# Two fused graph networks: GpSimd's diagonal product ahead of the power, VectorE's scaling first and its residual additions in one row

**Trace summary.** One profiled execution on the slowest core, in us unless ns is written; L12 is line 12 of the kernel. 1 busy time (PEld: TensorE's weight loads), 2 busy tenths in 40 slices (PEclk: granted clock), 3 DMA queues, 4 the chain that ended last, 5 costly groups with the idle time before them and its releaser, 6 DMA issues.

```text
span 1768.8 us, 31350 instructions
## 1 busy us (share of the span) xinstructions
PE 1702.6 (96%) x9920; PEld 1614.7 (91%) x9920; DVE 1372.2 (78%) x3191; ACT 643.6 (36%) x1402; POOL 857.5 (48%) x916
## 2 busy tenths in 40 slices
PE   7999999999999999999499999999999999999994
PEld 6899999999999999998399999999999999999994
DVE  3766685867677576767578989889898897988977
ACT  4343343334334333433332433433333333233332
POOL 4354354535445453543254654555555554555543
PEclk9999999999999999999799999999999999999997
DMA  7112030211212021111300201102012120111101
GB/s 230 38 44 77 26 94 3 74 42 54 64 38 81 3 74 42 60 39 45 119 25 15 79 21 54 59 21 86 6 54 59 36 78 0 55 59 36 54 1 36
DMA packets 82106, 92.05 MB, mean 52 GB/s; under 512 B 28784, under 2 KB 75888, under 8 KB 82032
## 3 DMA queue, kind: packets, MB, share of 16 engines
q1 hardware_dynamic: 82032, 91.24, 16.5%
HBM read 66.06 MB, written 25.17 MB: 52 GB/s over the span
## 4 chain that ended last, share of the span: by engine, by line
PE 46%; DVE 3%; issue 1%; POOL 0%; ACT 0%; POOLq 0%; DVEq 0%; ACTq 0%
PE core_bank L992 32%; PE core_bank L1004 7%; PE core_u L964 3%; PE core_bank L954 2%; PE core_u L984 1%; PE core_u L973 1%; PE core_u L976 1%; DVE n_hb L1252 0%; DVE n_em L1261 0%; DVE n_st L1282 0%; DVE core_o L1293 0%; DVE core_o L1317 0%; DVE core_o L1304 0%; POOL n_hl L1142 0%; DVE core_o L1278 0%
## 5 line engine op out<-in xcount | busy, mean ns | idle before, releaser
L992 PE MATMUL core_bank<-core_w,n_ht 128*128 128x384 f32 x3456 | 622.3, 336 | 0.8 <-DVE n_hb L1252 0.8
L992 PEld LDWEIGHTS core_bank<-core_w,n_ht 128*128 128x128 f32 x3456 | 598.3, 188 | 1.5 <-DVE n_hb L1252 1.2
L330 PE MATMUL core_bank<-n_ht,core_w 128*128 128x512 f32 x1728 | 410.5, 394 | 11.1 <-DVE core_w L602 6.6
L330 PEld LDWEIGHTS core_bank<-n_ht,core_w 128*128 128x128 f32 x1728 | 327.2, 190 | 78.4 <-issue 6.1
L1142 POOL TENSOR_TENSOR n_hl<-n_hb,n_hl 128x384 fp32r<-128x384 f32 x256 | 260.4, 1038 | 134.4 <-ACT n_hl L1070 132.8
L1070 ACT ACTIVATE n_hl<-n_hb 128x384 fp32r<-128x384 f32 x256 | 127.9, 523 | 414.4 <-DVE n_hb L1252 414.4
L548 POOL TENSOR_TENSOR n_hl<-n_hb,n_hl 128x384 fp32r<-128x384 f32 x128 | 119.6, 945 | 214.9 <-ACT n_hl L440 214.9
L643 DVE TENSOR_TENSOR n_n<-core_bank,n_n 128x512 fp32r<-128x512 f32 x192 | 131.5, 687 | 116.5 <-ACT n_n L424 108.0
L353 PE MATMUL core_bank<-core_w,n_ht 128*128 128x384 f32 x1152 | 215.4, 337 | 0.0
L353 PEld LDWEIGHTS core_bank<-core_w,n_ht 128*128 128x128 f32 x1152 | 200.0, 188 | 2.5
L424 ACT ACTIVATE n_n<-core_bank 128x512 fp32r<-128x512 f32 x192 | 114.3, 596 | 239.3 <-PE core_bank L330 239.3
(11 more groups left out here) (117 smaller groups left out, 2205.6 us busy)
## 6 DMA issues: line engine op xcount, KB each, us to landing
n_f<-in_x_t SPq DMA_DIRECT2D x48, 256.0 KB, 4.1
core_x<-in_x SPq DMA_DIRECT2D x16, 768.0 KB, 4.6
x<-core_o SPq DMA_DIRECT2D x16, 768.0 KB, 3.8
core_x<-x SPq DMA_DIRECT2D x16, 768.0 KB, 4.4
out<-core_o SPq DMA_DIRECT2D x16, 768.0 KB, 4.0
n_xt<-x SPq DMA_DIRECT2D x15, 768.0 KB, 4.7
core_a<-in_adj SPq DMA_DIRECT2D x32, 64.0 KB, 3.0
n_at<-in_adj_t SPq DMA_DIRECT2D x32, 64.0 KB, 3.0
```

Of the source, the lines that this page charges most:

```text
L330: last = pe.matmul(ps[:, :], lhsT=W[l][side][a][:, k, c * P:(c + 1) * P], rhs=HT[g][b][:, k, :], start=(k == 0 and j == 0), stop=(k == KC ...
L992: last = pe.matmul(ps[:, 0:D], lhsT=HT[g][:, a, c, t * P:(t + 1) * P], rhs=W[l][m][b][:, c, :], start=(c == 0 and j == 0), stop=(c == KC - ...
```

**Starting point.**

- time, median of 3: 1769.51 us
- profiled execution, its own time / its span: 1770.5 / 1768.8 us
- busy: TensorE / VectorE / GpSimd / ScalarE: 96% / 78% / 48% / 36%
- second network's bias addition, VectorE L1252: 545 ns each
- scaling, VectorE L1304: 861 ns each, 128 times
- gain, VectorE L1293: 864 ns each, 128 times
- low part, GpSimd L1142: 1038 ns each, 256 times

**Task.**

```python
u = einsum('bid,bjd->bij', h, h) / temper
delta = softmax(u) * adjacency
attn = delta / (sum(delta) + 1e-10)
hl, hs, hr = h @ wl.T + b_l, h @ ws.T + b_s, h @ wr.T + b_r
ctx = (attn * upper) @ hl + diagonal(attn)[..., None] * hs + (attn * lower) @ hr
o = (ctx - mean) / sqrt(var + 1e-12) * g + beta
h = relu(o)                       # after two layers: layernorm(x + h)
```

**Modification.** GpSimd issues its diagonal product for the next instance at the end of this one, before the power of this one, and no longer at the start of the next, behind the power. VectorE scales the first two tiles before any bias addition, the other two behind the first one, and the four residual additions stand together behind the masking (`mask_exp`).

```diff
@@ GpSimd
             def body(it, first=False, last=False):
                 for k in range(INST):
                     l, g = divmod(k, PAIR)
+                    ahead = (it + (k == INST - 1), *following(k))
                     on = not (last and k == INST - 1)
-                    diagonal(it, l, g)
                     split_r(it, l, g, 0)
...
                         masks(it + (k == INST - 1), following(k)[1])
+                    if on:
+                        diagonal(*ahead)
                     deviation(it, l, g)
 
             masks(0, 0)
+            diagonal(0, 0, 0)
             body(0, first=True)
@@ VectorE
                     ended = {}
-                    add_bias(it, l, g, 0, (UPPER, LOWER))
                     if k or not first:
                         ended.update(scale(it, before, pl, pg, range(0, 2)))
-                    add_bias(it, l, g, 0, (SELF,))
+                    add_bias(it, l, g, 0, (UPPER,))
                     if k or not first:
                         ended.update(scale(it, before, pl, pg, range(2, GT)))
-                    add_bias(it, l, g, 1, (UPPER,))
+                    add_bias(it, l, g, 0, (LOWER, SELF))
+                    add_bias(it, l, g, 1)
+                    mask_exp(it, l, g)
                     if ended:
-                        residual(it, before, pg, range(0, 2), ended)
-                    add_bias(it, l, g, 1, (LOWER,))
-                    if ended:
-                        residual(it, before, pg, range(2, GT), ended)
-                    add_bias(it, l, g, 1, (SELF,))
-                    mask_exp(it, l, g)
+                        residual(it, before, pg, range(GT), ended)
                     add_bias(it, l, g, 2)
                     diagonal(it, l, g)
```

**Estimate beforehand.** TensorE was taken to set the pace in the second network. 7 x 1.5 = 10.5 us, about 1 us in the last instance, a little in the fourth instances, less some tenths: about 11 us saved, so 1758.5 us, range 1755.5 to 1763.5.

**Effect.** Change in run time: +0.56%.

The kernel after took 1779.32 us (median of 5 runs), the one before, timed beside it, 1769.51 us: a ratio of 1.0056, 95% interval 1.0044 to 1.0068. It is slower by 9.8 us, where 11 us less were forecast. The profiled spans are 1777.6 and 1768.8 us, so the 8.8 us between them are what the traces have to account for.

A forecast was written before the change was run, and what follows sets the result against it.

The forecast's parts named there:

- may rise beside GpSimd's splits by some tenths: VectorE's residual pair, 1.22 us before, may slow by some tenths of a us beside GpSimd's splits, eating part of the gain.
- The 1.0 us that VectorE was to gain: Every instance: gain operations fall from 3.24 to 2.20 us, so VectorE comes about 1.0 us earlier to every point behind them.
- the 1.5 us in the first instance: First instance of each step: third transpose held 0.8 us by VectorE's bias addition, seven times; cost about 1.5 us per step.
- The other side that the forecast named: Scaling first returns banks later; TensorE waits about 0.5 us in each of 32 instances, time about 1785 us; slower: chance 0.06.

**Why the prediction was wrong.**

The forecast was 1758.5 us, 11 us faster; the time became 1779.32 us, 9.8 us slower than 1769.51 us.

- **The main cause is the residual row behind the masking.** An instance is one layer on one group, four to a step. The row of four additions took 4.32 us in the first instance of a step, where the two pairs of the kernel before took 2.23 us (1.01 and 1.22). The masking sets off GpSimd's 2.56 us subtraction of P by way of ScalarE, and the fourth addition ran into it: 2.71 us for 0.54. All of that stands ahead of the bias addition that TensorE waits for, whose wait grew from 0.82 to 1.85 us. With the residuals alone put back the kernel took 1762.7 us, 16.6 us less than the whole change; with that subtraction cut to 32 of 1024 columns, and VectorE's order as in the change, 1756.2 us; with the residual row as the only edit of the kernel before, 1810.4 us.
- **The step that failed** is what the forecast took off its gain for the moved additions: that the residuals "may rise beside GpSimd's splits by some tenths". That term of the sum was mis-sized: the rise was 2.09 us. The forecast had looked for the splits of the projections, about 1 us each, and had not followed what the masking releases, although the row was moved right behind it. The Trainium skill (SBUF — State Buffer, "Who interferes with whom") says that a VectorE instruction with two SBUF inputs contends with a GpSimd instruction that reads SBUF; its section "Summary: rules for kernel authors" adds that the second to issue is blocked until the first has finished. The trace agrees for this pair: the held addition reads two SBUF tiles, started 0.27 us behind GpSimd's subtraction and ended at 1332.97 us, behind GpSimd's end at 1332.55 us. It does not hold for every pair: the power, a GpSimd operation on 4 columns, left the gain operations that began behind it at 0.55 us each, and here the measurement decides.
- **The 1.0 us that VectorE was to gain, once the diagonal product no longer ran beside its multiplications by the gain, did not reach every instance.** These did fall from 3.24 to 2.20 us. But in the first instance of a step, the one with the large wait, VectorE's loop turn stands behind the gain: the next operation began 3.63 us after the gain's start both before and after, and idle time grew from 0.39 to 1.43 us. With VectorE's loop written out the idle time went and the kernel took 1770.6 us for 1779.3. The idle time cost something only because the residual row had used up VectorE's reserve: with the subtraction shortened it was still 1.52 us, and TensorE did not wait. The Trainium skill (Runtime: NRT & Kernel Launch, "Instruction fetch mechanics") says that a branch to a target outside the window at hand makes the engine fetch instructions first; the runs show that the wait belongs to the loop, not what it is spent on.
- **The diagonal product's move was still worth most of what was forecast, by another road.** Alone it took the kernel to 1760.5 us, 9.0 of the 11 us that were forecast for the whole change. The fourth instance has no loop turn, so its 1.04 us, less 0.29 us by which TensorE became faster, were carried into the first: the gain there began 1.76 us behind TensorE's run of 81 matmuls, for 2.50 us. In the whole change the longer residual row of the fourth instance (4.36 us in the trace) gave this back, and the gain began at 2.51 us again.
- **Scaling ahead of the bias additions did save on the scaling**, 2.29 us for 3.33, but not in the sum. It moves GpSimd's splits to a later place: with scaling first and the residuals in their old place, the first residual pair took 2.36 us for 1.01, and the kernel 1762.7 us, 2.2 us more than with the diagonal product alone.
- **The account of the first instance closes.** Scaling started 6.14 us behind TensorE's run, as before (6.13 us to the first bias addition then); 1.04 us came off the scaling, 2.09 us went onto the residuals: 1.05 us later, and TensorE's wait grew by 1.03 us. With 0.23 us in the fourth instance and 0.1 us of slip, most of it ahead of the wait, that is 1.35 us for the step. Five of the seven steps go like this. In two of them TensorE's granted clock also fell to 0.50 behind the wait, for another 1.1 and 1.0 us. In the first and the last of the seven no loop turn stands in between, and they lost 0.4 to 0.5 us each with the fourth instance.
- **What had been read rightly**: TensorE bounds, and the 1.5 us in the first instance were to be had, though not quite in all seven: the wait was 0.8 us five times, and 0.3 and 0.4 us in the first and the last. With the long subtraction shortened every instance took 26.9 us and the time was 1756.2 us, below the forecast.
- **The other side that the forecast named, about 1785 us, came near the time by luck.** It rested on scaling first making TensorE wait some 0.5 us in each of 32 instances. The undisturbed instances became no longer (26.93 for 26.95 us), and with scaling first and the residuals put back the kernel was faster than before, 1762.7 us.

**What to carry to other kernels.**

Before moving an operation behind another, follow what that other one releases on the remaining engines and with what delay: the masking's end plus ScalarE's 1.07 us put GpSimd's longest operation exactly over the moved row. A VectorE operation with two SBUF inputs was safe here where GpSimd had just been given nothing, or only operations of a few columns. Time saved in the last operations ahead of a loop's end is lost while the loop turn takes longer than they do (3.63 us here, for 2.20 us of gain), so look for an idle stretch put down to "issue" at the head of the body. And a wait of TensorE can cost more than its length: look at the granted clock behind it.

**What the runs showed of the hardware.**

- One GpSimd operation held one VectorE addition, and the length of the hold followed the GpSimd operation: 2.71 us beside a subtraction of 1024 columns (2.56 us); with 32 columns (0.46 us) the whole row took 2.21 us.
- A GpSimd operation does not hold by its duration alone. The power, 1.31 us on 4 columns, ran beside the gain, and the four gain operations took 2.20 us, 0.55 us each, no more than undisturbed ones.
- VectorE's loop turn took 3.63 us from the start of the last four operations of the body in the kernel before and in the one after, whether those lasted 3.24 or 2.20 us, and 3.61 to 3.72 us in three of the other runs. In the kernel before all but 0.39 us of it were hidden, and so it could be overlooked.
- A stall of TensorE was followed by a lower clock in some instances and not in others. In the kernel after, the granted clock fell to 0.50 behind two of five waits of 1.85 to 1.87 us; with the residual row alone, at or behind four of five waits of 2.9 to 3.0 us in the middle steps; behind the waits of 0.8 us of the kernel before, never. One such stretch made a first instance 1.0 to 1.1 us longer. What decides whether the clock falls stays open.
